# One order string for an attention unit with five runs of column tiles, and the MLP's first loads begun in the last two units

## What was changed

`ORDER` becomes one string for a whole unit, in which every piece of work has its own letter: `V` values, `D` denominators, `j` one product of the projection, `!` the sending of the maxima, `g t r p n` VectorE's steps, `w a` ScalarE's. The values lag two key tiles behind the unit's scores. `probs` is a ring of six buffers of one key tile in place of three of two. The x chunk, the attention chunk, the gate bias and three weight pieces that the MLP needs first are loaded at the second `V` of unit 62 into places whose owners are done, and the tail's orders on all engines are rewritten: GpSimd's residual is cut into four parts that stand between projections, two projections stand ahead of the last denominator, and 6 instead of 8 weight pieces are split in it.

```diff
-    STEPS = KT // 2
-    LAST = STEPS - 1
-    ORDER = (("mssm*mssm", "mssmm*mssmm"), ("mssm*mssm", "mssm*ssm"),
-             ("mssm*ssm", "mssm*ssm"), ("mssm*!mssm", "mssmm*mssm"))
-    LEAD = sum(x.count("m") for x in ORDER[-1])
+    ORDER = ("sgmsmsmsmDsmsmmssmasVDmssmsmmswDVtmrmmspssmVVV!n"
+             "VssmjmjmjjsjmsmssmjmjsmsjmjssmsmjsjmsmmjsssmmVV")
+    LAST = KT - 1
+    SUMMED = KT - 2
+    AHEAD = 0
+    LEAD = N_MAX + AHEAD - ORDER.split("!")[0].count("m")
+    PV_LAG = 2
+    RING = 6
...
-        probs = [s2(f"probs{i}", [P, GH, 2, CH]) for i in range(3)]
+        probs = [s2(f"probs{i}", [P, GH, CH]) for i in range(RING)]
...
+        last = Region(top=True)
+        gate1_bias = last("gate1_bias", [P, D])
...
+        x1 = [last("x1_0", [P, TT, D])]
+        xn_mlp = last("xn2", [P, TT, D])
...
-        x1 = [s3("x1_0", [P, TT, D])]
-        xn_mlp = s3("xn2", [P, TT, D])
...
-            return min(N_MAX * (u + 1) + 2, N_MAX * NU) + u
+            return min(N_MAX * (u + 1) + AHEAD, N_MAX * NU) + u
...
+                values = 0
+                for what in ORDER:
+                    if what == "!" and u + 1 < NU:
+                        send_max(sp, u + 1)
+                    elif what == "V":
+                        values += 1
+                        if values == PV_LAG and half == 0 and G + 1 < NGRP:
+                            if u:
+                                sp.wait_ge(pe_pv, KT * u)
+                            load_values(sp, G + 1)
+                        if values == PV_LAG and u == NU - 2:
+                            load_first_chunk(sp)
+                    elif what == "g" and tile >= 1:
+                        store_gated(sp, tile - 1)
...
         def pe_attention(pe, at):
...
+                scores, values, dens, products = 0, 0, 0, 0
+                for what in ORDER:
+                    if what == "s":
+                        pe_score(pe, u, *divmod(scores, GH))
+                        scores += 1
+                    elif what == "m":
+                        pe_maximum(pe, at)
+                    elif what == "!" and u + 1 < NU:
+                        pe_send_max(pe, at, u + 1)
+                    elif what == "V":
+                        if values >= PV_LAG:
+                            pe_values(pe, u, values - PV_LAG)
+                        elif u:
+                            pe_values(pe, u - 1, values - PV_LAG + KT)
+                        values += 1
+                    elif what == "D" and u:
+                        pe_denominators(pe, u - 1, dens)
+                        dens += 1
+                    elif what == "j" and u - PROJ_LAG >= 0:
+                        if products == 0:
+                            pe.wait_ge(dve_attn, u)
+                        pe_project_product(pe, u - PROJ_LAG, DEN_BANK, products)
+                        products += 1
...
+                        if h == 0 and k >= RING:
+                            pu, pk = divmod(k - RING, KT)
+                            act.wait_ge(pe_pv, k - RING + 1)
+                            if pk >= SUMMED:
+                                act.wait_ge(pe_den, 3 * pu + pk - SUMMED + 1)
+                            else:
+                                act.wait_ge(pool_sum, sums_done(pu, pk))
...
+        def load_first_chunk(sp):
+            sp.wait_ge(pe_pv, KT * (NU - 2))
+            sp.wait_ge(pe_st, 32 * (NU - 2))
+            sp.wait_ge(pe_smax, ring_of_send(NU - 3) + 1)
+            for i in range(2):
+                sp.wait_ge(a_gated[i], 16 * (TT // 2))
+            load_x1(sp, 0)
+            load_gated(sp, 0)
+            load_gate1_bias(sp, 0)
+            for m in range(3):
+                load_weights(sp, m)
 
         def sp_tail(sp):
             store_gated(sp, TAIL[0] - 1)
             store_gated(sp, TAIL[0])
 
             sp.wait_ge(pe_den, 3 * NU)
-            for i in range(2):
-                sp.wait_ge(a_gated[i], 16 * ((TAIL[0] + 1 - i) // 2))
-            sp.wait_ge(pool_sum, sums_done(NU - 1, 2))
+            sp.wait_ge(pool_sum, sums_done(NU - 1, SUMMED - 1))
             sp.wait_ge(act_weighted, NU)
             sp.wait_ge(dve_gated, TAIL[0] + 1)
-            load_x1(sp, 0)
-            load_gated(sp, 0)
-            load_gate1_bias(sp, 0)
-            load_weights(sp, 0)
-            done = 0
-            loaded = 1
-            for tile in TAIL[1:]:
+            load_rows3(sp, 0)
+            loaded = 3
+            for n, tile in enumerate(TAIL[1:], 1):
                 store_gated(sp, tile)
-                if done < TAIL_SPLITS:
-                    while loaded < done + 3:
-                        load_weights(sp, loaded)
-                        loaded += 1
-                    done += 1
-            load_rows3(sp, 0)
-            return done, loaded
+                if n in (3, 4, 6, 7, 8):
+                    load_weights(sp, loaded)
+                    loaded += 1
+            return TAIL_SPLITS, loaded
...
         def pe_tail(pe):
             at = TAIL[0]
-            pe_values(pe, NU - 1, LAST, 0)
-            pe_values(pe, NU - 1, LAST, 1)
-            pe.wait_ge(dve_gated, at)
+            for kt in range(KT - PV_LAG, KT):
+                pe_values(pe, NU - 1, kt)
+            pe.wait_ge(dve_smax, FIRST_TAIL)
+            pe_project(pe, at, tail_bank(at))
             pe_denominators(pe, NU - 1, 0)
             pe_denominators(pe, NU - 1, 1)
-            pe.wait_ge(dve_smax, FIRST_TAIL)
-            pe_project(pe, at, tail_bank(at))
+            pe_project(pe, at + 1, tail_bank(at + 1))
             pe_denominators(pe, NU - 1, 2)
-            for n, tile in enumerate(TAIL[1:], 1):
+            for n, tile in enumerate(TAIL[2:], 2):
                 if n >= 3:
                     pe.wait_ge(dve_gated, tile - 2)
                 pe_project(pe, tile, tail_bank(tile))
-                if n in (5, 6):
-                    pe_transpose_h(pe, 0, (2 * n - 10, 2 * n - 9))
+                if n in (6, 7):
+                    pe_transpose_h(pe, 0, (2 * n - 12, 2 * n - 11))
...
         def pool_tail(pool):
-            for n in TAIL[:4]:
-                pool_project(pool, n)
+            pool_project(pool, TAIL[0])
+            for n in (1, 2, 3, 4):
+                pool_project(pool, TAIL[n])
+                pool_residual_part(pool, 0, n - 1)
             pool.wait_ge(pe_den, 3 * NU)
             pool.wait_ge(act_weighted, NU)
-            pool_residual(pool, 0)
-            done = 0
-            for n, tile in enumerate(TAIL[1:], 1):
-                if n + 3 < len(TAIL):
-                    pool_project(pool, TAIL[n + 3])
-                if done < TAIL_SPLITS:
-                    pool_weights(pool, done)
-                    done += 1
-            return done
+            pool_project(pool, TAIL[5])
+            pool_weights(pool, 0)
+            pool_project(pool, TAIL[6])
+            pool_weights(pool, 1)
+            pool_project(pool, TAIL[7])
+            pool_project(pool, TAIL[8])
+            for m in range(2, TAIL_SPLITS):
+                pool_weights(pool, m)
+            return TAIL_SPLITS
```

More of the change, by code:

```diff
@@ L147, in build_block @@
         k_stack = [early("k_stack0", [ROWS, GH, L], fp32r)]
-        q_stack = [early(f"q_stack{i}", [ROWS, GH, CH], fp32r) for i in range(2)]
+        q_stack = [None, early("q_stack1", [ROWS, GH, CH], fp32r)]
         v_group = [early("v_group0", [P, KT, P])]
+        q_stack[0] = early("q_stack0", [ROWS, GH, CH], fp32r)
         max_part = early("max_part", [P, N_MAX])
@@ L197, in build_block @@
         rows3 = s3("rows3", [P, 4, D])
-        gate1_bias = s3("gate1_bias", [P, D])
         stats2 = s3("stats2", [P, TT, 6])
@@ L268, in piece_of, with slot, sums_done @@
             return (n + 1) * P > RAW
[L270 to L278, removed]
+        def slot(u, kt):
+            return (u * KT + kt) % RING
+        def sums_done(u, kt):
+            return (SUMMED - 1) * u + max(kt, 1)
         def sp_stage1(sp):
@@ L976, in store_gated, with pe_score @@
                          gated[n % 2][:, :]).then_inc(a_gated[n % 2], 16)
-        def pe_score(pe, u, s, h, j):
+        def pe_score(pe, u, kt, h):
             G = u // NCH
-            kt = 2 * s + j
-            n = u * 32 + s * 8 + h * 2 + j
-            if s == 0 and h == 0 and j == 0:
+            n = (u * KT + kt) * GH + h
+            if kt == 0 and h == 0:
                 pe.wait_ge(a_m[u % 3], 32 * (u // 3 + 1))
@@ L990, in pe_score, with pe_values @@
                       q_stack[u % 3][0:ROWS, h, :], start=True, stop=True).then_inc(pe_st, 1)
-        def pe_values(pe, u, s, j):
+        def pe_values(pe, u, kt):
             G = u // NCH
-            kt = 2 * s + j
-            if j == 0:
-                pe.wait_ge(act_exp, u * 32 + s * 8 + 8)
+            pe.wait_ge(act_exp, (u * KT + kt + 1) * GH)
             if kt == 0:
@@ L1003, in pe_values @@
                               v_group[G % 2][:, kt, h * HD:(h + 1) * HD],
```

(178 more changed lines are left out.)

## The computation

```python
tp = (silu(time_emb) @ Wt + bt)[:, None, :]
shift_msa, scale_msa, gate_msa, shift_mlp, scale_mlp, gate_mlp = split(tp, 6)
h = layernorm(x, g1, be1) * (1.0 + scale_msa) + shift_msa
q, k, v = h @ Wqkv + bqkv                          # 16 heads of 32
attn = softmax(einsum('blhd,bmhd->bhlm', q, k) * HD ** -0.5)
h = einsum('bhlm,bmhd->blhd', attn, v) @ Wproj + bproj
x = x + gate_msa * h
h = layernorm(x, g2, be2) * (1.0 + scale_mlp) + shift_mlp
h = gelu(h @ W1 + b1, approximate=False) @ W2 + b2
x = x + gate_mlp * h
...
xn = x * rsqrt(mean(x * x) + 1e-6) * rms_weight
return xn * (1.0 + scale) + shift                  # scale, shift from cond and w_proj
```

## The kernel as it stood

| what | value |
| --- | --- |
| time, median of 3 runs | 4077.33 us (4074.07 to 4079.95) |
| the profiled execution, its time / its span | 4073.34 us / 4071.6 us |
| TensorE busy (matmul) / weight load | 98% / 65% of the span |
| VectorE, ScalarE, GpSimd busy | 61%, 44%, 47% |
| from 1400 to 1800 us (attention): TensorE, VectorE, ScalarE, GpSimd busy | 400.00, 313.03, 236.02, 323.36 us |
| from 2500 to 2600 us (end of attention, tail): TensorE busy | 76.45 us |
| the 12 products of a projection in a row, first start to next work's start | 2.74 us (1615.75 to 1618.49) |
| a full product's start to the start of the column tiles behind it | 0.33 us (1602.54 to 1602.87) |
| one row maximum on VectorE / one exp on ScalarE / one sum of GpSimd | 683 / 599 / 4593 ns |

### Profiler output for the unedited kernel

The page is one execution under the profiler, slowest core; times in us unless marked ns, Lnnn a source line. Parts: engine busy times, 40 slices in busy tenths (PEclk is TensorE's granted clock), DMA queues, the critical chain, the costliest instruction groups (busy, mean ns, idle before and its releaser), DMA issues.

```text
span 4071.6 us, 51447 instructions
## 1 busy us (share of the span) xinstructions
PE 3995.4 (98%) x19723; PEld 2648.5 (65%) x19723; DVE 2473.4 (61%) x4020; ACT 1795.4 (44%) x3220; POOL 1923.4 (47%) x530
## 2 busy tenths in 40 slices
PE   8999999999999999999999999799999999999998
PEld 6778875445455455454455544588888888888886
DVE  3665557887777777777777775234445443344442
ACT  2222224665565555655555556333333333333332
POOL 1000005888788787887887878632211122231111
PEclk9999999999999999999999999999999999999999
DMA  5444463233323323323323330411110111201110
GB/s 199 175 173 176 183 210 102 53 73 76 75 64 82 78 53 84 76 55 84 74 65 74 74 78 26 142 55 42 34 42 34 42 39 50 62 34 42 34 42 21
DMA packets 184993, 323.70 MB, mean 80 GB/s; under 512 B 14452, under 2 KB 53428, under 8 KB 184748
## 3 DMA queue, kind: packets, MB, share of 16 engines
q1 hardware_dynamic: 184748, 320.41, 27.7%
HBM read 201.77 MB, written 117.54 MB: 78 GB/s over the span
## 4 chain that ended last, share of the span: by engine, by line
PE 94%; DVE 1%; DMA 1%; issue 1%; POOL 1%; ACT 1%; SPq 0%; POOLq 0%; ACTq 0%; DVEq 0%
PE psum L527 13%; PE psum L989 13%; PE psum L1002 12%; PE psum L428 10%; PE psum L430 9%; PE psum L429 9%; PE psum L1510 6%; PE psum L1514 6%; PE psum L1512 6%; PE psum L1018 4%; PE psum L1029 1%; PE psum L1031 1%; PE psum L1033 1%; PE psum L1472 1%; PE psum L463 1%
## 5 line engine op out<-in xcount | busy, mean ns | idle before, releaser
L817 DVE TENSOR_REDUCE max_part<-psum 128x1 f32<-128x512 f32 x2048 | 1298.6, 683 | 351.6 <-PE psum L527 340.8
L1121 ACT ACTIVATE probs<-psum 128x512 f32<-128x512 f32 x2048 | 1071.6, 599 | 686.1 <-PE psum L989 683.8
L1241 POOL TENSOR_TENSOR prob_sum<-prob_sum,probs 128x2048 f32<-128x2048 f32 x256 | 1175.8, 4593 | 111.7 <-ACT probs L1121 92.5
L1643 DVE TENSOR_TENSOR g_parts<-g_full,g_parts 128x512 fp32r<-128x512 f32 x256 | 311.7, 1217 | 776.0 <-ACT g_parts L1552 776.0
L527 PE MATMUL psum<-k_stack,q_stack 96*128 96x512 f32 x2048 | 758.2, 419 | 3.0 <-DVE max_part L817 1.3
L989 PE MATMUL psum<-q_stack,k_stack 98*128 98x512 f32 x2048 | 675.7, 411 | 4.9 <-DMA q_stack<-negmax_lo 2.5
L527 PEld LDWEIGHTS psum<-k_stack,q_stack 96*128 96x128 f32 x2048 | 387.5, 189 | 295.2 <-DVE max_part L817 235.9
L989 PEld LDWEIGHTS psum<-q_stack,k_stack 98*128 98x128 f32 x2048 | 372.1, 189 | 290.9 <-ACT probs L1121 250.2
L1548 ACT ACTIVATE g_full<-psum,cols 128x512 f32<-128x512 f32 x256 | 176.5, 690 | 823.4 <-PE psum L430 823.0
L1710 POOL TENSOR_TENSOR y_out<-y_out,rows 128x512 f32<-128x512 f32 x64 | 82.4, 1289 | 947.4 <-DVE y_out L1681 947.4
L1002 PE MATMUL psum<-probs,v_group 128*32 128x512 f32 x4096 | 517.4, 600 | 0.9 <-ACT probs L1121 0.9
(11 more groups left out here) (152 smaller groups left out, 4731.7 us busy)
## 6 DMA issues: line engine op xcount, KB each, us to landing
qk_parts<-qk_out SPq DMA_DIRECT2D x128, 512.0 KB, 2.8
k_stack<-qk_parts SPq DMA_DIRECT2D x96, 512.0 KB, 7.0
q_stack<-qk_parts SPq DMA_DIRECT2D x192, 256.0 KB, 9.4
x_in<-in_x SPq DMA_DIRECT2D x16, 1024.0 KB, 5.4
v_rows<-v_out SPq DMA_DIRECT2D x64, 256.0 KB, 2.0
v_group<-v_rows SPq DMA_DIRECT2D x32, 512.0 KB, 12.1
gated_attention<-gated SPq DMA_DIRECT2D x64, 256.0 KB, 4.6
x<-in_x SPq DMA_DIRECT2D x16, 1024.0 KB, 7.9
```

The source lines that it names most:

```text
L817: dve.reduce_max(max_part[:, n:n + 1], psum[:, SMAX[at.turn % 3], :], AX.X).then_inc(dve_smax, 1)
L1121: act.activation(probs[slot(u, s)][:, h, j, :], psum[:, ST[k % 3], :], ACT.Exp, scale=SCALE).then_inc(act_exp, 1)
L1241: pool.tensor_tensor(prob_sum[u % 2][:, :, :], prob_sum[u % 2][:, :, :], probs[slot(u, s)][:, :, j, :], ALU.add).then_inc(pool_sum, 1)
```

## A guess before measuring

TensorE's slots were taken to set the attention's time, and its wait for GpSimd the tail's. From 4077 us, 57 us in the attention and 14 us in the tail came off, giving 4006 us, range 3982 to 4036 us.

## On the chip

The edit saved 1.6% of the run time.

The changed kernel takes 4012.48 us (median of 4 runs, 4011.15 to 4012.99) against 4076.52 us for the kernel before (median of 4 runs), run beside it. The ratio is 0.9842 with a 95% interval of 0.9825 to 0.9859, so 64 us were saved. The profiled execution has a span of 4009.4 us against 4071.6 us, 62.2 us less, and the two traces tell where that lies.

A forecast was written before the change was run, and what follows sets the result against it.

The forecast's parts named there:

- A run of column tiles costs 0.34 us besides its steps: TensorE in the attention: each run costs 0.34 us beyond 0.86 us a step; six runs instead of seven save 0.34 us a unit.
- The transpose inside a run makes six runs of five: Attention unit: the sending transpose starts only after a drain, so the new order's five runs count as six, against seven before.
- Short stalls: Attention unit: waits for late maxima or exps, 0.85 us before, largely go as letters are spread by engine pace; 0.3 us left.
- VectorE just keeps up over 44 full products: Second half of the new unit string: 16 maxima of about 0.65 us over 44 products of 0.23 us.
- 0.9 us times 64 units, 57 us: Attention: a unit falls from 30.04 to 29.15 us, 0.9 us less, over 64 units 57 us.
- 14 us in the tail: Tail: early loads and the residual cut between projections win back 14 us of TensorE's 22.1 us wait for GpSimd's attn_lo.
- Nothing was expected in the MLP: MLP: the forecast sum has no term for it, only 57 us and 14 us for attention and tail.
- The way to the slower side: Attention: VectorE or the six-buffer ring falls behind, stalls over 1.2 us a unit, 4101 us; slower by over 0.2%: chance 0.03.

## Afterwards

### Why the prediction came out near, and which of its terms were off

The prediction was 4006 us with a range of 3982 to 4036 us, and 4012.48 us was measured. Below, a step is one key tile's values or denominators, made in four column tiles side by side; a run is steps in a row with no full product between them; a unit is one of the 64 rounds of the attention, with scores, maxima, values and, from the tenth unit on, a projection. The main cause of the 64 us is the new order of a unit: with the old order put back into the otherwise changed kernel it took 4058.56 us, 46 us more, and a unit with a projection went from 29.21 us back to 30.07 us.

- **A run of column tiles costs 0.34 us besides its steps.** This held. With two of the runs cut apart by full products that stood beside them, and no work added, a unit became 0.68 us longer and the kernel 41 us slower. The Trainium skill states the rule in "TensorEngine Tiling (Array Packing)", section "Key Properties": changing the tiling mode drains TensorE, changing the tile alone does not. The traces agree: denominators behind a step of values follow after 0.88 us, a full product behind a single step after 1.00 us, and the product behind that one comes 0.10 us late as well.
- **The transpose inside a run makes six runs of five.** This held too. Three steps of values took 2.72 us until the transpose that sends the maxima, as long as until a full product (2 x 0.86 + 1.00 us), and with the transpose moved behind the fourth step, and VectorE's normalisation moved ahead of it so that no projection product waits, the kernel took 3991.23 us, against 4014.08 us with the normalisation moved and the transpose left in the run. By the Trainium skill, "TensorEngine Tiling (Array Packing)", section "Restrictions", column tiling excludes the transpose mode for fp32 inputs; the trace agrees in so far as the transpose starts only after a drain.
- **Short stalls (TensorE waiting briefly for VectorE's maxima or ScalarE's exps) shrink from 0.85 to 0.3 us a unit.** Nearly. A unit with a projection takes 29.21 us; 76 products at 0.228 us, eleven steps at 0.86 us and six runs at 0.34 us make 28.8 us, so about 0.4 us of stalls are left. Of the 0.83 us, then, 0.34 us is the one run fewer and about 0.5 us the finer mixing of maxima, scores and projection products. The first is measured by itself, the second only by subtraction, in two ways that agree: the new order with two runs more, eight, took 29.89 us a unit and the old order with seven 30.07 us, so 0.18 + 0.34 = 0.52 us are not the runs'. The reason given, that VectorE just keeps up over 44 full products, held with room: where it set the pace it took 0.60 us a maximum and not 0.65 us, 9.6 us for 16 against 10.0 us of products.
- **0.9 us times 64 units, 57 us, was mis-sized: the attention gave 45.1 us.** This is the term that failed. The price of one unit, taken from units with a projection, was multiplied over all. The first nine units have no projection; there the second half of a unit puts 16 maxima of VectorE (0.60 us each, 9.6 us) against 32 products (7.3 us), those products took 9.4 us with TensorE's weight loads waiting for VectorE's maxima, and a unit took 28.07 us after and 27.95 us before. The saving was 46.0 us in the 54 units behind the tenth, 0.85 us each, and ahead of them 0.9 us were lost.
- **14 us in the tail: 11.2 us was measured.** The mechanism was right: TensorE's wait for GpSimd's attn_lo fell from 22.1 us to 6.0 us, and with the loads back in the tail the kernel took 4027.55 us. Here attn_lo is the low part of an attention tile, which GpSimd makes and the projection needs. What was missed is that a wait of 5.0 us stays, since four of GpSimd's sums for the last unit (18.7 us) stand ahead of that attn_lo, and that 3.6 us of waiting for the normalised MLP input took the place of part of the old wait. Behind each of the two, products ran 0.43 us apart instead of 0.23 us for a while, about 2.5 us lost each time. That was not new: the kernel before had such stretches behind its waits of 9.0 and 5.6 us, about 1.9 us each.
- **Nothing was expected in the MLP, and it gave 5.9 us.** Of that, 1.7 us is in its first chunk, where a gap of 1.73 us of TensorE before the third product group fell to 0.26 us. The other 4.2 us are spread over the 15 chunks behind it, and their cause stays open.

Summed, -0.9 + 46.0 + 11.2 + 1.7 + 4.2 = 62.2 us, the difference of the two spans. The forecast of 71 us was 12 us too high in the attention, 3 us in the tail, and 6 us too low in the MLP. That the total came out only 6 us off is in part luck, since the MLP's gain, which nobody had foreseen, made up for half of the attention's shortfall. The way to the slower side, new stalls of over 1.2 us a unit, did not come in units with a projection; its mechanism was seen in the other nine, where the stalls ate the 0.34 us saved and 0.12 us more. Its price did not follow from its own terms: 1.2 us less 0.34 us is 0.86 us a unit and not 0.6 us, 55 us in 64 units and not 38 us.

### What to carry to other kernels

When TensorE is the bound and works in column tiles part of the time, count its runs, not its steps: each entry and exit has a price of its own, and a small transpose of fp32 inside a run is an exit and an entry. Before moving such a piece, look at what stands behind it on the other engines: here moving one transpose cost 26 us until one VectorE instruction was moved with it, and then saved 23 us. A price per repetition must be multiplied only over repetitions of that kind; units that lack part of the work have another bottleneck.

### What the runs showed of the hardware that was not expected

TensorE's products in the MLP ran slightly faster in the changed kernel: over 180 us in the second and third chunks single products stood 0.2299 us apart on average, 0.2307 us before, with no more or longer waits, and from the second chunk's transposes to the end it is 1376.0 us against 1380.2 us. In the traces of all seven kernels with the new buffers it is 1376.0 to 1376.3 us. Buffers of the x chunk, the MLP input and the gate bias stand elsewhere in memory, and the residual comes in halves; which of the two does it was not tried, so the cause stays open. VectorE's instruction that makes g_parts in the MLP, of the same shape in both kernels, also became faster (first the kernel before, then the changed one):

```profile
L1643 DVE TENSOR_TENSOR g_parts<-g_full,g_parts 128x512 fp32r<-128x512 f32 x256 | 311.7, 1217 | 776.0 <-ACT g_parts L1552 776.0
L1648 DVE TENSOR_TENSOR g_parts<-g_full,g_parts 128x512 fp32r<-128x512 f32 x256 | 263.2, 1028 | 818.3 <-ACT g_parts L1557 818.3
```

Its mean fell from 1217 to 1028 ns. From the second chunk on it takes 0.69 us in both traces where GpSimd computes nothing at the same time; where the two overlap it takes 3.7 us on average before and 2.7 us after. GpSimd's instructions for the gated residual take 4.7 us before and, in halves, 2.6 us after. That this is what lets TensorE run faster is not shown.

After the 5.0 us wait in the tail, the 12 products of the projection behind it ran about 0.43 us apart and the next ones 0.23 us again. The same came behind the 3.6 us wait: eight transposes about 0.21 us apart instead of 0.11 us, then nine products 0.43 us apart. That is the lower of the clock's two levels, 1.2 GHz, against 2.4 GHz, and the granted clock of the changed kernel shows it:

```profile
2510.00:2515.00 5.00, 5.00 (x16) 3.54 (x19) 0.06 (x1) 0.06 (x1) 3.02 (x2) 0.54 0.00 0
2515.00:2520.00 5.00, 5.00 (x32) 2.59 (x28) 0.85 (x2) 0.79 (x2) 3.64 (x2) 1.00 0.15 56
...
2541.30:2545.30 4.00, 4.00 (x12) 3.13 (x11) 2.80 (x4) 1.28 (x3) 0.52 (x1) 0.50 1.01 303
```

The columns are the stretch and its length, then busy us (and instructions) of TensorE, its weight loads, VectorE, ScalarE and GpSimd, then the granted clock, the DMA share and GB/s. In the kernel before, waits of 9.0 and 5.6 us in the tail were followed by products 0.43 us apart, one of 3.3 us by products 0.23 us apart.
